# A graph network of two layers: the edges in two halves, with a ring of staged rows

## What was changed

Each half of the edges (98 steps) gets its own order by source, with its own region of the table. The u rows and places go into rings of 32 steps. The two stages share one block: steps 0 to 125 hold scatter steps alone, steps 126 to 199 hold a scatter step and a src-ordered step each, and then 148 src-ordered steps follow. The counts and ranks of half 2, the marks and the tables for layer 1 are made by `hooks` in the scatter steps. The copies of m1 parts go from GpSimd to VectorE and ScalarE. The attribute columns come transposed from the host and share one matmul with the one-hot of 112 destinations. The gathers of the last rows run in the same block. The pieces below are, in this order, the rings and constants, SyncE, GpSimd, VectorE, TensorE and ScalarE.

```diff
-                ur = sb(t, "u", [P, 4, 4, F])
+            ring_u = sb(t, "ring_u", [P, 4 * RG, F])
+            ring_p = sb(t, "ring_p", [P, 4 * RG], I32)
...
+                K0 = CS + RG - 4
+                C_STEPS = CG + 4
+                KS = C_STEPS - K0 + 1 & -2
+                def room(eng, i):
+                    if i >= RG:
+                        eng.wait_ge(sent[i % 4], 64 * ((i - RG) // 4 + 1))
+                def alone_until(i):
+                    return isinstance(i, int) and i <= KS
+                def pick_bank(banks, i, u):
+                    return banks[0] if isinstance(i, int) and i < KS else banks[u % 2]
...
+                            if isinstance(i, int) and i in (0, GS):
+                                groups_sent(sp, CS if i == 0 else CG)
...
-                        pipeline(pool, CG, [(0, send)])
+                        for i in range(CG):
+                            wait(pool, sent[i % 4], 64 * (i // 4))
+                            pool.wait_ge(place_ready, i + 1)
+                            pool.wait_ge(u_ready, i + 1)
+                            for j in range(4 * (i % RG), 4 * (i % RG) + 4):
+                                pool.indirect_dma_start(u_d, bass.IndirectOffsetOnAxis(ring_p[:, j:j + 1], 0),
+                                                        ring_u[:, j, :], None).then_inc(sent[i % 4], 16)
...
+                        pool.wait_ge(stored, GS)
+                        for b in range(NB):
+                            pool.indirect_dma_start(agg_all[:, b, :], None, s_d,
+                                                    bass.IndirectOffsetOnAxis(last_i[:, 0, b:b + 1], 0)).then_inc(agg_in[b % 4], 16)
+                        for b in range(NB):
+                            at = offsets(nc, mybir.EngineType.Pool, need_row[:, b:b + 1], GB)
+                            pool.wait_ge(stored, at[0])
+                            pool.indirect_dma_start(agg_2[:, b, :], None, s_d,
+                                                    bass.IndirectOffsetOnAxis(last_i[:, 1, b:b + 1], 0)).then_inc(agg_in2[b % 4], 16)
...
-                                v.tensor_scalar(ohlo[:, u, j, :], iota_b[:, 0:SL], key[:, u, 1, j:j + 1], None, ALU.is_equal)
+                            for table, to, size in ((lo_f, ohlo[:, u], SL), (dloc, ohd[:, i % 2], BD), (hi_f, ohhi[:, i % 2], HIW)):
+                                last = v.tensor_tensor(to, bcast(table[:, now].rearrange("p (c a j) -> p c a j", a=1, j=2), P, 2, size, 2),
+                                                       bcast(iota_2[:, 0:size].unsqueeze(1), P, 2, size, 2), ALU.is_equal)
...
+                            for j in range(2):
+                                last = v.tensor_copy(m1_s[:, u % 2, j, :], m1[:, bass.ds(at[j], 3 * F)])
...
+                        order = [("d", 4, scan), ("c", 3, advance), ("c", 3, same_step), ("c", 3, coarse), ("c", 4, across_steps), ("c", 3, fine),
+                                 ("c", 4, put), ("c", 0, onehot), ("d", 0, onehot_b), ("d", 0, stage)]
+                        for now in range(C_STEPS):
+                            for kind, lag, work in order:
+                                step([(kind, lag, work)], kind, CG if kind == "c" else GB, now - (0 if kind == "c" else K0))
+                            hooks(now)
+                        pipeline(dve, GB, [(lag, work) for kind, lag, work in order if kind == "d"], done=C_STEPS - K0, early=KS + 4)
...
-                            m.matmul(ps_u.rearrange("p j f -> p (j f)"), attrT[:, u, :], we_s[:].rearrange("p j f -> p (j f)"),
-                                     start=True, stop=False, skip_group_check=True)
+                            wait(pe, msg_ready, i if alone_until(i) else i - 1)
+                        order = [("c", 1, turn), ("d", 3, net), ("c", 3, product), ("d", 5, turn_top), ("c", 3, count), ("c", 2, equal), ("d", 1, pre_u)]
...
-                            s.copy(ur[:, u], ps_u).then_inc(u_ready, 1)
+                            s.copy(ring_u[:, at:at + 4, :], ps_u).then_inc(u_ready, 1)
+                            for j in range(2):
+                                last = s.copy(m1_s[:, u % 2, 2 + j, :], m1[:, bass.ds(at[j], 3 * F)])
```

More of the change, by code:

```diff
@@ L43, in sizes, with pipeline @@
     return nb, q, ns
-def pipeline(eng, count, stages, cool=0, unroll=4):
+def pipeline(eng, last, stages, done=0, cuts=(), cool=0, unroll=4, early=8):
     most = max(lag for lag, _ in stages)
-    warm = most + 2 * unroll
-    warm += -warm % unroll
-    end = (count - cool) // unroll * unroll
+    ends = [0, *cuts, last]
     def turn(k, u):
@@ L58, in turn, with straight, step @@
             n, v = k + (u - lag) // unroll, (u - lag) % unroll
-            if isinstance(k, int) and not 0 <= unroll * n + v < count:
+            i = unroll * n + v
+            if isinstance(k, int) and not 0 <= i < last:
                 continue
-            stage(unroll * n + v, v, n)
-    def straight(first, last):
-        for t in range(first, last):
+            stage(i, v, n)
+    def straight(lo, hi):
+        for t in range(lo, hi):
             turn(t // unroll, t % unroll)
[L66 to L70, removed]
+    for a, b in zip(ends, ends[1:]):
+        lo = max(done, a + most + (early if a == 0 else 0))
+        lo += -lo % unroll
+        hi = (b - (cool if b == last else 0)) // unroll * unroll
+        if hi - lo < 2 * unroll:
+            continue
+        straight(done, lo)
+        with eng.Fori(lo // unroll, hi // unroll) as k:
             for u in range(unroll):
                 turn(k, u)
-    straight(end, count + most)
+        done = hi
+    straight(done, last + most)
+def step(stages, of, count, t):
+    for kind, lag, stage in stages:
+        i = t - lag
+        if kind == of and 0 <= i < count:
+            stage(i, i % 4, i // 4)
 def offsets(nc, engine, row, last):
@@ L130, in gnn @@
     KA = edge_attr.shape[1]
-    POS = NS * P
+    ND = NP // BD
+    assert ND * BD == NP and BD + KA == P and ND <= HB
+    QS = QE // 2
+    CS = QS // 4
+    assert QS % 8 == 0
+    NSS = QS + NB + 1
+    NSS += -NSS % 4
+    POS = NSS * P
+    POS2 = 2 * POS
     NH = 2 * NB
+    HIW = NH + 2
     G = NS // 4
+    GS = NSS // 4
+    assert GS <= P and HIW <= P
     HN = NS // 2
@@ L217, in gnn @@
         eb1_s = sb(whole, "eb1_s", [P, D])
-        pads_set = sem(whole, "pads_set")
+        tails_set = sem(whole, "tails_set")
+        passed = sem(whole, "passed")
+        rec_moved = sem(whole, "rec_moved")
+        x_back = sem(whole, "x_back")
+        agg_in = [sem(whole, f"agg_in{k}") for k in range(4)]
+        agg_in2 = [sem(whole, f"agg_in2{k}") for k in range(4)]
         node_w_in = sem(whole, "node_w_in")
         wo1_set = sem(whole, "wo1_set")
+        with ExitStack() as t:
+            ring_u = sb(t, "ring_u", [P, 4 * RG, F])
+            ring_p = sb(t, "ring_p", [P, 4 * RG], I32)
@@ new lines, in gnn, with hist_onehots @@
+            m2 = sb(layer0, "m2", [P, ND * F])
+            bank = [ps(layer0, f"bank{k}", [P, 512]) for k in range(8)]
+            def hist_onehots(dve, v, c, ohlo, ohhi, g, s):
+                u = g % ohlo.shape[1]
+                wait(dve, c.counted, g - ohlo.shape[1] + 1)
+                now = slice(s * QS + 8 * g, s * QS + 8 * g + 8)
+                for table, oh, size in ((lo_f, ohlo, SL), (hi_f, ohhi, NH)):
+                    last = v.tensor_tensor(oh[:, u], bcast(table[:, now].rearrange("p (c a j) -> p c a j", a=1, j=2), P, 4, size, 2),
+                                           bcast(iota_2[:, 0:size].unsqueeze(1), P, 4, size, 2), ALU.is_equal)
+                last.then_inc(c.onehots, 1)
@@ new lines, in chunks_pe @@
+            def chunks_pe(pe, m, c, of_m, of_d):
+                pe.wait_ge(c.chunks_set, 1)
+                for h in range(2):
+                    part = slice(h * QE // 2, (h + 1) * QE // 2)
+                    m.matmul(of_d[h][:, 0:QE // 2], onesh[0:ND, :], c.begun[0:ND, part], start=True, stop=True)
+                    m.matmul(of_m[h][:, 0:QE // 2], onesh[0:ND, :], c.split[0:ND, part], start=True, stop=True)
+                m.matmul(of_m[1][:, QE // 2:QE // 2 + 2 * ND], onesh[0:ND, :], c.diag[0:ND, :], start=True, stop=True).then_inc(c.chunks_out, 1)
@@ new lines, in chunks_act, with row @@
+            def chunks_act(act, s_, c, of_m, of_d):
+                def row(to, of, scale, bias):
+                    return s_.activation(to, of, ACT.Copy, scale=float(scale), bias=float(bias))
+                act.wait_ge(c.chunks_out, 1)
+                for h in range(2):
+                    part = slice(h * QE // 2, (h + 1) * QE // 2)
+                    row(off_c[:, part], of_d[h][:, 0:QE // 2], BD, -BD).then_inc(c.off_set, 1)
+                s_.copy(split_b[:], of_m[1][:, QE // 2:QE // 2 + 2 * ND]).then_inc(c.off_set, 1)
+                for h in range(2):
+                    part = slice(h * QE // 2, (h + 1) * QE // 2)
```

(107 more changed lines are left out.)

2265 lines of the change are left out of this document (1169 added, 1096 removed).

## The program it belongs to

```python
msg_1 = x @ W_m1.T + b_m1                       # 96 columns
msg_2 = x @ W_m2.T + b_m2
msg_e = edge_attr @ W_me.T + b_me               # 16 columns in
msg = relu(msg_1[src] + msg_2[dst] + msg_e)
msg = relu(msg @ W_net.T + b_net)
agg = segment_max(msg, src)                     # 0 where a node has no edge
x = layernorm(x + x @ W_o1.T + b_o1 + agg @ W_o2.T + b_o2)
# layer 1
m = gelu(concat(x[src], x[dst]) @ eW1 + eb1) @ eW2 + eb2
s = segment_sum(m, dst)
x = layernorm(x + x + gelu(concat(x, s) @ nW1 + nb1) @ nW2 + nb2)
```

## The kernel as it stood

| | before |
|---|---|
| timed runs, median (lowest to highest) | 3815.32 us (3814.55 to 3818.74) |
| span of the profiled execution, first to last instruction | 2838.6 us |
| TensorE busy | 2320.7 us (82%) |
| VectorE busy | 2036.0 us (72%) |
| GpSimd busy | 1860.7 us (66%) |
| ScalarE busy | 1000.7 us (35%) |
| indirect stores of the scatter stage | 194.0 to 1188.0 us |
| loads of the src-ordered stage | 1205.7 to 1682.8 us |
| mean granted TensorE clock | 0.969 of full speed |

### Profiler output for the unedited kernel

One profiled execution on the slowest core, in us unless ns is written; L12 is line 12 of the kernel. 1 busy time (PEld: TensorE's weight loads), 2 busy tenths in 40 slices (PEclk: granted clock), 3 DMA queues, 4 the chain that ended last, 5 costly groups with the idle time before them and its releaser, 6 DMA issues. The chain is left out here.

```text
span 2838.6 us, 89638 instructions
## 1 busy us (share of the span) xinstructions
PE 2320.7 (82%) x22430; PEld 2014.7 (71%) x22431; DVE 2036.0 (72%) x9631; ACT 1000.7 (35%) x2286; POOL 1860.7 (66%) x2595
## 2 busy tenths in 40 slices
PE   7778888888888888799999988876677777777777
PEld 6578777777777777477777766766677666777777
DVE  8678777777777777777787877566666666666666
ACT  7334333333333333144444447222222222222225
POOL 1047777777777777654444437677777777777774
PEclk9789999999999999899999998899999999999999
DMA  5021111111111111188888973222222222222221
GB/s 187 29 57 47 45 45 45 45 45 45 45 45 45 45 45 48 35 218 228 226 226 225 227 194 78 54 54 54 54 54 54 53 54 54 54 55 54 55 53 46
DMA packets 582003, 236.10 MB, mean 83 GB/s; under 512 B 512256, under 2 KB 553772, under 8 KB 581676
## 3 DMA queue, kind: packets, MB, share of 16 engines
q1 hardware_dynamic: 298020, 98.53, 15.3%
q0 software_dynamic: 52736, 93.92, 11.6%
q10 hardware_dynamic: 231176, 42.79, 7.5%
HBM read 142.39 MB, written 98.65 MB: 85 GB/s over the span
## 5 line engine op out<-in xcount | busy, mean ns | idle before, releaser
L1041 POOL DMA_INDIRECT edge_in_src_order<-u,place x784 | 756.6, 965 | 259.9 <-issue 185.2
L1714 POOL DMA_INDIRECT a_rows<-src_table,idx x782 | 742.2, 949 | 248.8 <-issue 237.9
L1791 PE MATMUL ps_h<-a_rows,ident 128*128 x1664 | 237.8, 286 | 247.3 <-SPq L1723 185.4
L1791 PEld LDWEIGHTS ps_h<-a_rows,ident 128*128 128x128 f32 x1664 | 202.6, 192 | 278.9 <-issue 278.7
L1411 POOL COPY m_s<-m 128x144 f32 x832 | 234.0, 325 | 244.0 <-PE ps_pre L1458 242.9
L1831 ACT ACTIVATE h<-ps_h 128x512 f32<-128x512 f32 x208 | 124.2, 597 | 743.6 <-PE ps_h L1796 653.9
L1760 DVE TENSOR_SCALAR ohd_f<-iota_b,dloc_c 128x128 f32<-128x128 bf16 x832 | 199.1, 312 | 209.8 <-PE ps_s L1805 204.1
L1434 DVE TENSOR_TENSOR_SCAN top<-same,top,ps_net 96x512 f32<-96x512 bf16 x207 | 264.1, 1276 | 97.9 <-PE ps_net L1465 97.6
L1335 ACT COPY u<-ps_u 128x384 f32<-128x384 f32 x196 | 93.7, 478 | 604.1 <-DMA edge_in_src_order<-u,place 581.7
L1258 PE MATMUL ps_u<-we_s,attrT 128*128 128x384 f32 x392 | 173.8, 525 | 158.9 <-ACT u L1335 158.9
L1748 DVE TENSOR_TENSOR hsumT<-hsumT,ps_s 128x128 f32 x832 | 238.2, 286 | 84.4 <-DVE deg L1750 1.8
(11 more groups left out here) (357 smaller groups left out, 5400.8 us busy)
## 6 DMA issues: line engine op xcount, KB each, us to landing
u_in<-edge_in_src_order SPq DMA_DIRECT2D x208, 192.0 KB, 3.4
running_max<-row ACTq DMA_DIRECT2D x208, 192.0 KB, 4.2
rowt<-src_row SPq DMA_DIRECT2D x208, 130.0 KB, 3.7
key_b<-edge_keys ACTq DMA_DIRECT2D x832, 1.5 KB
edge_in_src_order<-u,place POOLq DMA_INDIRECT x784, 2.2
a_rows<-src_table,idx POOLq DMA_INDIRECT x782
edge_attributes<-in_edge_attr SPq DMA_DIRECT2D x8, 784.0 KB, 12.0
attr_in<-edge_attributes SPq DMA_DIRECT2D x196, 32.0 KB, 1.9
```

The lines of the kernel that those rows point to most:

```text
L1041: pool.indirect_dma_start(u_d, bass.IndirectOffsetOnAxis(place[:, u, j:j + 1], 0), ur[:, u, j, :], None).then_inc(sent[u], 16)
L1714: pool.indirect_dma_start(a_rows[:, 4 * u + j, :], None, a_d, bass.IndirectOffsetOnAxis(idx[:, u % 4, j:j + 1], 0)).then_inc(got[u % 4], 16)
L1791: m.matmul(ps_h[k][:, j, :], ident[:], a_rows[:].rearrange("p c d -> p (c d)")[:, bass.ds(slot[j], D)], start=(j == 0), stop=False, skip_g ...
```

## Measured

New time over old: 0.9955, so close to no change.

The kernel after the change takes 3804.07 us (median of 7 runs, 3788.70 to 3806.07) against 3815.32 us before (3811.99 to 3819.58, 7 runs): a ratio of 0.9955, interval 0.9938 to 0.9971. That is 11 us less, where 130 us had been forecast.

A forecast was written before the change was run, and what follows sets the result against it. GpSimd's indirect stores and ScalarE's waits were taken to bound the scatter stage, TensorE the src-ordered stage. Savings of 51 us (1472 to 1421), 50 for gathers and 30 for setup, with 977 us unchanged, gave 3685 us, range 3560 to 3800.

The forecast's parts named there:

- the block of both stages: Scatter and src-ordered stages together: 1472 us before, 1421 us after, 51 us less.
- the first term: Scatter stage: 5.06 us per step before; GpSimd's stores need about 992 us after, the ring letting other engines run ahead.
- A second term: Last part, 148 src-ordered steps alone: 2.5 us per step, 370 us.
- The first part (126 scatter steps alone) in 570 us: Scatter steps before the double steps: ends between 496 and 638 us, middle taken for the table work put there.
- A double step in 6.5 us, 74 of them in 481 us: Steps of both kinds: VectorE about 3.9 + 1.9 us, TensorE 4.2 + 2.3 less some work; 6.5 us with hand-overs.
- Overlap: In 74 steps both kinds run together: 6.5 us, where a scatter step took 5.06 and a src-ordered step 2.31.
- The last 148 src-ordered steps in 370 us, 2.5 us each: After the double steps: m1 copies moved to VectorE and ScalarE, with shorter buffers, 2.5 us against 2.31 before.
- The gathers of the maxima hide under half 2, 50 us less: Gather of the running maxima, about 62 us, hides mostly under the second half: 50 us less.
- Setup 30 us less: Setup before the first scatter: counts only half the edges, some 30 us less.
- 977 us left unchanged: Whole kernel: the 977 us by which the timed run exceeds the traced span stay as they are.
- The other side: Single PSUM banks and two-deep buffers: double steps 9 us, last part 2.9 us, about 4000 us; slower by over 0.2%: 0.16.

The follow-up runs named there:

- second trace: Kernel before with its two waits on loaded values bounded below by zero, run once for a trace: 3777.88 us, span 3776.2 us.

## Looking back

### Why the prediction was wrong

The forecast was 3685 us (3560 to 3800); the kernel took 3804, only 0.45% less than before. That it would be faster came out right, but not by the forecast's own sum: the block of both stages, forecast 51 us shorter, was 84 us longer in the traces, and the setup and the end gave back 100. The step that failed is the first term: that a scatter step takes 5.06 us because GpSimd issues four indirect stores, that a ring of 32 steps lets the other engines run ahead so that the first part takes 570 us, and that the 977 us by which the timed runs exceed the traced span could be left as they are. In a trace of the kernel before at the timed runs' length a scatter step takes 7.1 us, and GpSimd waits there for work that waits for TensorE; after the change the first part took 912 us. A second term failed with it: the last part, forecast at 370 us, took 481.

**The main cause.** In the timed runs TensorE stalls while GpSimd issues indirect DMAs without a break: about four to five microseconds into a run it falls from 48 matmuls in 4.0 us to 12 in 7.4 us, with no wait that the profile names. Then the granted clock falls to 0.50 (1.2 GHz) and the next 35 matmuls take 4.8 us. The run ends when GpSimd has no places left, which TensorE's stalled work should have made. A ring of 32 steps takes away GpSimd's and ScalarE's waits on each other, but not this. So the scatter steps stayed at 7.4 us (7.1 before), against the 3.7 us that TensorE needs when the stores are plain. Pauses of about 1.5 us after every four stores, with the ring as it is and nothing left out, brought the kernel to 3513 us against 3785 us for the kernel before beside it (ratio 0.927, where the change alone has 0.9955). The same number of stores then went out at a higher rate, four in 6.5 us instead of 7.4, and TensorE did the same work. That shows that the unbroken runs, and not TensorE's work or the number of stores, took back what the ring should have given.

The runs alone are not all of it. The trace of the kernel before from which the forecast was made has unbroken stores from 350 to 1150 us (two starts are never more than 1.35 us apart) and no such stall, so something that no run here varied takes part. The runs with plain stores and with pauses were not spared by that: layer 1's loop took about 1450 us in them, where that trace has 979.

The Trainium skill, page "SBUF — State Buffer", section "SBUF: two separate sides", has engine and DMA accesses to SBUF on separate ports, and TensorE waiting for nobody there. No run here tests that: the stalled matmuls have 0.19 to 0.42 us in the profile, but their ends are modelled, and where between the queue and the engine the time goes is not shown.

Point by point:

- *The first part (126 scatter steps alone) in 570 us.* It took 912 us (142.9 to 1054.8), at 7.2 to 7.4 us a step: as long as 126 steps of 7.1 us before, so the ring gained nothing there.
- *A double step in 6.5 us, 74 of them in 481 us.* It took 8.1 us, 599 us in all (1054.8 us to the last store at 1653.8). With the indirect stores replaced by plain ones it was 5.5 us, with a pause after every four indirect stores 7.1. The engines' sum was no worse than assumed; the stall was.
- *Overlap.* With the src-ordered steps begun only after all scatter steps, the kernel took 3900 us, 131 us more than the change does beside the same kernel before, and 114 us more than that kernel. This part of the mechanism was right, and without it the change would have made the kernel slower.
- *The last 148 src-ordered steps in 370 us, 2.5 us each.* They took 481 us (1653.8 to 2134.9), 2.8 us each and 61 us of stall during the gathers. The copies of m1 parts had been taken off GpSimd; with VectorE's two and their loads of offsets left out, a step took 2.39 us instead of 2.80, so these cost 0.41 us per step, where the forecast had added 0.2 us to the 2.31 of before for them and for shorter buffers. VectorE was busy for only 119.75 of 150 us before, but loads of offsets count as no busy time.
- *The gathers of the maxima hide under half 2, 50 us less.* The end after the last scan did get shorter, by 51 us (143.7 to 92.5). But the 49 gathers of half 1, back to back, stopped the src-ordered steps for 61 us, so the move gained nothing. Issued one at a time they held up nothing while they lasted, and the kernel took 26 us less.
- *Setup 30 us less.* 49 us (191.7 to 142.9).
- *977 us left unchanged.* They lie for the most part in the scatter stage and in layer 1's loop: a second trace of the kernel before, at the timed runs' length, has 398 us more in the first and 459 us more in the second, and the same 490 us for the src-ordered stage. The gap of a quarter of the time between trace and timed runs was the warning that stage rates of that trace should not carry the sum.
- *The other side* (double steps of 9 us through single buffers, a last part of 2.9 us a step, 4000 us) came closer in its steps than the forecast, but for another reason, and the same stall was in the kernel before too, so the change did not come out slower by it.

Between the second trace of before and the trace of after, the time from the first store to the last scan goes from 1908 to 1992 us (+84). At the step times of the second trace (7.10 us for a scatter step, 2.36 for a src-ordered one) the first part is 17 us longer than its 126 steps were before, where the forecast had it 68 shorter (570 against 638). The double steps are 73 us shorter than their parts (70 scatter and 74 src-ordered steps), where the forecast had 44. The last part is 165 us longer than the 134 steps left of the old 208, where the forecast had 60. So the first part missed by 85 us and the last by 105. Setup gives back 49 us and the end 51; from layer 1's first gather on, where the code is unchanged, after was 33 us longer. That makes +16 us for these two executions, while the medians say -11. The two were run at different times, with the kernel before at 3785 us beside the one and 3815 us beside the other; some 30 us of such a ledger may belong to that, and its parts are good to no better.

Two things stay open. Why a long run of indirect DMAs stalls TensorE was not found; the runs show only that pauses cut it, from 24% to 10% of TensorE's time idle with no wait named. And in the shorter trace of before TensorE waits only for ScalarE while GpSimd stores without a break; what spared that execution was not tried.

### What to carry to other kernels

When the timed runs exceed the traced span by a third, as here, find a trace at the timed length before costing a stage; unchanged code whose rate differs between the two shows where the gap lies. An engine idle for over a quarter of its time, most of it on "issue", while another issues indirect DMAs back to back is a sign of this stall, and a short pause between groups of such DMAs is a cheap trial (here 6.9% less time). Work moved off an engine that is not the bottleneck should be priced on its new engine with its offset loads, which no busy time shows.

### What the runs showed of the hardware

- An indirect DMA of 128 rows takes GpSimd 0.94 to 0.96 us with 0.30 us between two, stores and gathers alike. A plain store of the same tile takes 0.54 us.
- In the timed runs, unbroken runs of indirect DMAs slow TensorE. In the scatter steps after the change it made 6.5 matmuls per us over all; with runs of four and a pause of 1.5 us it made 8.7. During 49 back-to-back gathers and just after them, four src-ordered steps were made in 71.7 us where 25 would have fitted.
- The Trainium skill, page "Perfetto Trace Analysis", section "DMA Instruction — SWDGE (GPSIMD)", says that the end of such an instruction in the profile is when its descriptors are written, not when the data has moved. The trace agrees: the instruction ends after 0.96 us, and the zero rows that GpSimd stores plainly after the change land 1.8 us after their issue (median), though they take it 0.55 us.
- The granted clock followed the stalls: 1.00 (2.4 GHz) in the 4.0 us before a stall, 0.50 (1.2 GHz) in the 4.8 us after it, while TensorE ran without gaps again. Over longer stretches it was 0.76 in the scatter steps after the change, 0.90 with pauses, and 1.00 with plain stores, where TensorE was 98% busy.
